# Masks of the first eight attention units on GpSimd instead of VectorE

## The edit

Pool gets a `pool_mask` with its own semaphore and masks units 0 to 7; DVE's `mask` begins with the next unit that needs one. Pool ran `rsqrt(1)`, `rsqrt(2)`, `rsqrt(3)` one after the other; now the masks stand among them. PE waits for Pool's semaphore in the first eight units.

```diff
+POOL_MASKS = KPC * SIDES          # 8
+        masked_by_pool = sem("masked_by_pool")
+            def pool_mask(u):
+                qc, _, kb, _ = unit(u)
+                lo, cols, at = masked_columns(qc, kb)
+                pool.wait_ge(exped, 2 * u + 2)
+                tiles = probs[:, u % RING, :, lo:lo + cols]
+                pool.tensor_tensor(tiles, tiles, allowed[:, at:at + cols].unsqueeze(1).to_broadcast([P, HG, cols]), ALU.mult
+                                   ).then_inc(masked_by_pool, 1)
...
             bound_of(0)
-            for c in range(1, CHUNKS):
-                rsqrt(c)
+            pool.wait_ge(masks_ready, 1)
+            rsqrt(1)
+            for u in range(POOL_MASKS):
+                pool_mask(u)
+                if u == 3:
+                    rsqrt(2)
+            rsqrt(3)
             finished(pool.memset(square_sum[:], 0.0))
             pool.memset(fine[:], 1.0).then_inc(fine_ready, 1)
-            pool.wait_ge(masks_ready, 1)
...
             for u in range(UNITS):
-                if u >= 2 and MASKS[u - 1] > MASKS[u - 2]:
+                if u >= POOL_MASKS + 2 and MASKS[u - 1] > MASKS[u - 2]:
                     mask(u - 2)
...
                 pe.wait_ge(exped, 2 * u + 2)
-                if MASKS[u + 1] > MASKS[u]:
-                    pe.wait_ge(masked, MASKS[u + 1])
+                if u < POOL_MASKS:
+                    pe.wait_ge(masked_by_pool, u + 1)
+                elif MASKS[u + 1] > MASKS[u]:
+                    pe.wait_ge(masked, MASKS[u + 1] - POOL_MASKS)
```

## What the kernel has to compute

```python
x = x + attn(layernorm(x))           # 16 heads of 16, batch 4, 2048 tokens, width 256
x = x + tanh(layernorm(x) @ w @ a1 @ a2 + bias)
# attn: blocked = (j <= i) & (j >= i - 16)
scores = where(blocked, -inf, (q / sqrt(16)) @ k.T)
ctx = softmax(scores) @ v ; out = ctx @ w_o + b_o
```

## Where the time went without the edit

| what | value |
|---|---|
| time, median of 3 runs | 335.11 us (334.27 to 335.94) |
| profiled execution, its own time | 335.22 us |
| its span on the slowest core (core 2) | 333.4 us (cores: 329.0 to 333.4) |
| PE busy | 301.7 us, 90% |
| ACT busy | 264.2 us, 79% |
| DVE busy | 167.9 us, 50% |
| Pool busy | 55.8 us, 17% |
| chain that ended last | PE 57%, ACT 13%, DVE 13%, issue 10% |

### Its profile

How to read it: one execution, slowest core, us unless ns; L and a number is a source line. 1 busy time by engine, 2 the same in 40 slices (tenths; PEclk the granted TensorE clock), 3 DMA queues, 4 the chain that set the end, 5 groups by cost and what they waited for, 6 DMA issues and landing times.

```text
span 333.4 us, 5268 instructions; the slowest of 8 cores (329.0 to 333.4 us)
## 1 busy us (share of the span) xinstructions
PE 301.7 (90%) x2032; PEld 95.3 (29%) x2032; DVE 167.9 (50%) x333; ACT 264.2 (79%) x291; POOL 55.8 (17%) x97
## 2 busy tenths in 40 slices
PE   8576999999999996999999799999999999999790
PEld 8223243323122221222322222222222122323660
DVE  6769868741405989522016990400175734612850
ACT  0746678789999994898998889999999999887120
POOL 2121204930204527011001000200000001000420
PEclk9789899999999996999999999999999999999797
DMA  6700020203039313002000300120000000000201
GB/s 144 226 1 3 0 82 1 58 23 81 0 87 283 107 47 80 2 1 71 11 2 0 79 2 0 41 39 2 1 2 1 0 2 0 2 0 2 63 31 38
DMA packets 14302, 13.46 MB, mean 40 GB/s; under 512 B 1776, under 2 KB 14008, under 8 KB 14272
## 3 DMA queue, kind: packets, MB, share of 16 engines
q1 hardware_dynamic: 13856, 12.81, 13.7%
q10 hardware_dynamic: 416, 0.26, 0.4%
HBM read 9.31 MB, written 3.67 MB: 39 GB/s over the span
## 4 chain that ended last, share of the span: by engine, by line
PE 57%; ACT 13%; DVE 13%; issue 10%; DMA 3%; POOL 1%; SPq 1%; DVEq 0%; POOLq 0%; ACTq 0%
PE banks L1141 25%; PE banks L1124 16%; ACT probs L1029 12%; PE banks L1175 3%; PE banks L1211 2%; PE banks L1189 2%; DMA xin<-in_x 2%; PE banks L1076 2%; PE banks L1217 1%; PE banks L1204 1%; PE banks L1307 1%; DVE probs L747 1%; DVE parts L642 1%; DVE parts L639 1%; DVE stats L599 1%
## 5 line engine op out<-in xcount | busy, mean ns | idle before, releaser
L1029 ACT ACTIVATE probs<-banks 128x1024 f32<-128x1024 f32 x256 | 247.1, 1026 | 32.1 <-PE banks L1124 29.8
L1141 PE MATMUL banks<-probs,vs 128*32 128x512 f32 x1024 | 138.6, 615 | 5.8 <-DVE probs L747 5.8
L1124 PE MATMUL banks<-qs,ks 49*128 49x512 f16 x512 | 98.4, 389 | 6.4 <-ACT probs L1029 4.3
L1124 PEld LDWEIGHTS banks<-qs,ks 49*128 49x128 f16 x512 | 24.4, 92 | 145.1 <-ACT probs L1029 114.7
L747 DVE TENSOR_TENSOR probs<-probs,allowed 128x576 f32<-128x576 f32 (+2 forms) x36 | 25.7, 715 | 17.8 <-ACT probs L1029 17.4
L1141 PEld LDWEIGHTS banks<-probs,vs 128*32 128x32 f32 x1024 | 20.6, 108 | 36.8 <-issue 31.5
L511 POOL TENSOR_TENSOR square<-qk_f 128x512 f32<-128x512 f32 x12 | 13.4, 1115 | 100.7 <-DVE qk_f L696 100.3
L696 DVE TENSOR_SCALAR qk_f<-banks,bias_qk 128x512 f32<-128x512 f32 x10 | 7.5, 751 | 30.5 <-PE banks L1175 30.5
L1175 PE MATMUL banks<-xt,ws 128*128 128x512 f16 x60 | 19.4, 394 | 0.1
L708 DVE SCALAR_TENSOR_TENSOR vs<-banks,bias_v 128x128 f32<-128x128 f32 x32 | 7.1, 284 | 20.1 <-PE banks L1189 20.0
L642 DVE SCALAR_TENSOR_TENSOR parts<-qk_f,parts 128x512 f16<-128x512 f32 x12 | 16.2, 1351 | 0.4
(11 more groups left out here) (161 smaller groups left out, 220.7 us busy)
## 6 DMA issues: line engine op xcount, KB each, us to landing
ks<-k_parts SPq DMA_DIRECT2D x42, 64.0 KB, 2.5
xin<-in_x SPq DMA_DIRECT2D x5, 512.0 KB, 9.9
k_parts<-parts SPq DMA_DIRECT2D x7, 256.0 KB, 2.6
qs<-q_parts SPq DMA_DIRECT2D x18, 64.0 KB, 2.4
q_parts<-parts SPq DMA_DIRECT2D x3, 256.0 KB, 2.4
w_qkv<-in_w_qkv_t SPq DMA_DIRECT2D x1, 512.0 KB, 9.0
out<-xin SPq DMA_DIRECT2D x1, 512.0 KB, 3.5
out<-xin SPq DMA_DIRECT2D x4, 128.0 KB, 1.7
```

Of the source, the lines that this page charges most:

```text
L1029: act.activation(probs[:, u % RING, 2 * slot:2 * slot + 2].rearrange("p c q -> p (c q)"), scores[:, 2 * slot:2 * slot + 2].rearrange("p c ...
L1124: last = pe.matmul(scores[:, 2 * slot + e], ks[rows, pair, kb * P:(kb + 1) * P], qs[rows, pair, qc * CHUNK:(qc + 1) * CHUNK], start=True, ...
L1141: last = pe.matmul(outs[32 * c:32 * c + 32, side], vs[:, kb, at:at + 2 * HD], probs[:, u % RING, c], start=(kb == 0), stop=(kb == KBS - 1))
```

## Measured

New time over old: 1.0105, so slower.

| | median | runs |
|---|---|---|
| kernel before, beside it | 335.82 us (334.27 to 336.44) | 5 |
| kernel after | 339.79 us (338.07 to 340.38) | 5 |
| ratio | 1.0105, 95% interval 1.0072 to 1.0139 | |

By the ratio the change costs 1%, about 3.5 us. In the profiled execution of the kernel after (339.80 us) the cores of one die ran at a lower clock, so its rows and averages are taken from the other die (cores 0 to 3), and executions of that kind are left out of the ratios. On core 2 the span is 335.2 us after, against 333.4 us before.

A forecast was written before the change was run, and what follows sets the result against it. The prediction took PE as already the busy engine in the first eight units. It summed 0.5 us lost, 0.2 and 0.5 us gained, to about -0.2 us, and forecast 335.0 us, between 333.5 and 336.8 us.

The forecast's parts named there:

- the masks at the start cost up to 1.1 us on the normalisation: Loop start: mask 0 beside DVE's normalisation of chunk 1 loses up to 1.1 us, removed mask returns 0.7; PE 0.5 later.
- the keys of chunk 2 would come 0.6 us earlier: First eight units: with mask 7 off DVE, chunk 2's keys come about 0.6 us earlier, covering PE's 0.5 us wait.
- PE was already the busy engine: First eight units: PE waits only 0.2 us for a mask and 0.5 us for keys, nearly all that freeing DVE returns.
- a mask takes Pool about 1.5 us: First eight units: each mask takes Pool an estimated 1.5 us, with 2.4 us available before PE would wait.
- the way to slower: Masks from mask 4 on: Pool's masks take 2.6 us and end after weighing is due, about 337.2 us; chance of slower 0.17.
- the deviations come about when DVE reaches them: Pool's deviations of chunks 2 and 3, behind masks 3 and 7, come about when DVE reaches them; no size given.

## Afterwards

### Why the prediction was wrong

The main cause of the 1% is Pool's masks 0 and 1 running beside DVE's normalisation of x chunk 1. Its first two tiles then take 2.9 us instead of 0.75, and PE's transposes, which lead to everything behind them, start 2.2 us later. With only these two masks moved to Pool the ratio was 1.0099; with all eight moved but Pool waiting for the normalisation it was 1.0018.

- That the masks at the start cost up to 1.1 us on the normalisation, less 0.7 for the mask removed from DVE, so 0.5 us net: this is the step that failed, in both terms. The cost was 2.2 us and nothing came back. With the mask gone, DVE waited for PE's transposes in its place: the copy of their bank begins 0.63 us behind the normalisation in the kernel after (0.62 with all eight masks held back until the normalisation was done), and 0.58 us in the kernel before, where mask 0 stood between the two. These are its lines behind the normalisation, which ended at 31.57 us:

```profile
31.48 0.76 DVE L747 TENSOR_TENSOR probs<-probs,allowed 128x576 f32<-128x576 f32 x1
32.15 0.69 DVE L689 TENSOR_SCALAR xt<-banks 128x512 f16<-128x512 f32 x1
```

- That the keys of chunk 2 would come 0.6 us earlier, with mask 7 gone from DVE, and PE's wait of 0.5 us for them vanish: it failed too. Averaged over the cores this wait was 0.42 us before and 0.43 with masks 2 to 7 alone on Pool. (With all eight on Pool it was 0.1 us on cores 0 to 3, but there PE itself was 2.9 us behind.) A wait that the prediction did not have came instead, for the keys of chunk 1: DVE's split of them fell beside mask 3 and took 1.10 us instead of 0.43, and PE waited 0.8 us (cores 0 to 3) instead of 0.1.
- That PE was already the busy engine and freeing DVE could give back only some tenths of a microsecond: nothing in the runs speaks against it. With masks 2 to 7 alone on Pool, six masks off DVE, nothing was gained (1.0020).
- That a mask takes Pool about 1.5 us and is in time within the 2.4 us that PE leaves: it held. A mask took 1.39 us, and PE waited for none. So the way to slower that the prediction named, masks of 2.6 us that come too late for their weighing, did not happen; the loss came by another way.
- That the deviations come about when DVE reaches them: small miss. DVE stood idle 0.91 us for that of chunk 2, and PE did not notice. Nor did PE wait for the normalisation of chunk 2, which took 3.68 us beside masks 4 and 5.

The 1.1 us was read from one row of the kernel before, the normalisation of chunk 3, 2.52 us for four tiles "beside a busy Pool". That row is a sum over unlike neighbours, all shorter than a mask. Taken apart, the trace of the kernel before has these tiles of DVE:

```profile
55.94 0.52 DVE L622 TENSOR_SCALAR xin<-xin,mean_var,rstd 128x256 f32<-128x256 f32 x1 [1.47 <-POOL rstd L504]
...
56.38 0.69 DVE L622 TENSOR_SCALAR xin<-xin,mean_var,rstd 128x256 f32<-128x256 f32 x1
...
56.98 0.43 DVE L622 TENSOR_SCALAR xin<-xin,mean_var,rstd 128x256 f32<-128x256 f32 x1
...
57.33 1.12 DVE L622 TENSOR_SCALAR xin<-xin,mean_var,rstd 128x256 f32<-128x256 f32 x1
```

and Pool's work beside them:

```profile
55.78 0.53 POOL L554 MEMSET square_sum<- 128x512 f32 x1
56.37 0.55 POOL L555 MEMSET fine<- 128x512 bf16 x1
56.91 0.35 POOL L558 TENSOR_SCALAR allowed_edge<-allowed,first_half 128x16 f32<-128x16 f32 x1
57.25 1.06 POOL L511 TENSOR_TENSOR square<-qk_f 128x512 f32<-128x512 f32 x1
```

Beside Pool operations of 0.35 to 0.55 us a tile took 0.43 to 0.69 us; the last tile met one of 1.06 us and took 1.12. Each tile ended 0.14 or 0.15 us behind the Pool operation that it met. So the row already held the rule: a tile ends just behind the Pool operation that it runs into. For two masks of 1.4 us it gives 2.8 us for the first two tiles, against the measured 2.9.

The rule is also in the Trainium skill, "SBUF — State Buffer", section "SBUF: two separate sides": VectorE and GpSimd share one port pair, which a VectorE operation takes in a two-port mode or with two inputs in SBUF; it is an exclusive lock that is held for a whole instruction, and the one that comes second is blocked. The trace agrees: 1.49 and 1.48 us for two tiles beside masks of 1.45 and 1.50, and 0.57 to 0.58 us a tile when the masks were cut into quarters.

The loss in the loop comes in two steps, and the runs tell them apart. The first is the later start of PE's transposes, 2.2 us. The second is the stretch from the weighing of unit 4 to that of unit 6, 6.1 us instead of 5.4 on cores 0 to 3. With masks 0 and 1 alone on Pool the first was there in full (2.2 us) and the second was not (5.3 us). With masks 2 to 7 alone, or with all eight held back until the normalisation was done, the first was under 0.1 us and the second was there (6.0 and 6.1 us). So the second belongs to the later masks. It makes the stretch 0.6 to 0.7 us longer, and PE's wait for the keys of chunk 1 accounts for that: 0.7 to 0.8 us in these three kernels, 0.1 or less in the two without it. The granted clock over the first 25 us of the loop was lower, 0.845 on cores 0 to 3 against 0.90 before; but it was 0.845 as well with masks 0 and 1 alone, so it did not make the second step. The two steps add up to 2.9 us, within the interval of the ratio (2.4 to 4.7 us). Why 0.7 us are regained behind unit 6 was not followed up.

### What to carry to other kernels

Before an operation goes from VectorE to GpSimd, look at which VectorE operations will run beside it in time and who waits for them; a short step on the critical path can be held for the full length of the moved one (1.49 us instead of about 0.4 here). A row that groups several operations beside a "busy" neighbour adds up unlike cases; take it apart by instruction and match each to the one that it ran into. If such work is moved, gate it behind the critical step (1.0018 here instead of 1.0105); cutting it in short pieces gave back less (1.0066 with masks 0 and 1 cut by head). And look first at whether the engine that is freed was the one that others waited for: even gated, the moved masks gained nothing on the kernel before.

### What the runs showed of the hardware

Not every VectorE operation is held. With Pool's mask 2 running from 36.96 us beside their second half, the statistics of chunk 2 took as long as those of chunk 1 with Pool idle (1.40 against 1.39 us), and with masks 0 and 1 delayed into them, so did the copies from PSUM to f16 (0.69 us for a bank in both). The f32 normalisation within SBUF was held (1.49 us for a tile instead of 0.40), and so was the f32 to f16 scaling within SBUF that splits the keys (1.10 us instead of 0.43).

The Trainium skill, "VectorE: DVE Perf Modes", section "Mode 2×_2P — use both read ports for one tensor", says that operations with one source tensor in SBUF, such as `tensor_scalar`, can read it through both ports, and that PSUM has one read port for this engine. The normalisation and the scaling (held) and the copies from PSUM (not held) fall on the two sides of that line. The line alone does not sort the statistics, which read one tensor from SBUF and were not held.

In the normalisation it was DVE that was held: Pool's masks 0 and 1, which started first, took 1.45 and 1.50 us there, and mask 2, with no such neighbour, 1.40. But the hold goes both ways. In the kernel before, Pool's addition of epsilon began 0.05 us behind a mask of DVE and took 0.77 us, ending 0.06 us behind that mask, where it took 0.20 us with DVE idle:

```profile
37.31 0.76 DVE L747 TENSOR_TENSOR probs<-probs,allowed 128x576 f32<-128x576 f32 x1
37.36 0.77 POOL L503 TENSOR_TENSOR var_eps<-mean_var,eps 128x4 f32<-128x4 f32 x1 [7.21 <-DVE mean_var L602]
...
54.55 0.20 POOL L503 TENSOR_TENSOR var_eps<-mean_var,eps 128x4 f32<-128x4 f32 x1 [15.32 <-DVE mean_var L602]
```
